# Expert tiles of a routed feed-forward: bias read at the expert's address, no marker ahead of a scatter, scatters unrolled

### What does this kernel compute?

```python
xf = x.reshape(N, D)                                   # N = 4096, D = 128
logits = jnp.einsum('nd,ed->ne', xf, Wg)
top_logits, top_idx = jax.lax.top_k(logits, 2)
top_w = jax.nn.softmax(top_logits, axis=-1)
h = jax.nn.gelu(jnp.einsum('nd,ehd->neh', xf, W1) + b1[None], approximate=False)   # 512 hidden
all_out = jnp.einsum('neh,edh->ned', h, W2) + b2[None]
selected = jnp.take_along_axis(all_out, top_idx[:, :, None], axis=1)
out = jnp.sum(selected * top_w[:, :, None], axis=1)
```

### What was edited?

VectorE no longer copies the expert's bias row (128 x 128) into a small ring three tiles ahead; the bias addition reads it from the full table at the expert's address and loads the expert's number for that itself. GpSimd no longer runs a small multiplication that raised a semaphore ahead of each scatter, and VectorE no longer waits for that semaphore, nor for that of the bias copy. GpSimd's loop over 56 scatters becomes straight code. The semaphore of the weight copies is now raised once a tile.

```diff
             def scatter(t, u):
                 until(pool, s["f_y"], t + 1)
-
-                pool.tensor_tensor(seen_p[:, 1 + u:2 + u], half[:, 0:1], half[:, 0:1], ALU.mult).then_inc(s["f_seen"], 1)
                 pool.indirect_dma_start(
                     Y, bass.IndirectOffsetOnAxis(ap=xt[:, u, D + 1:D + 2].bitcast(I32), axis=0),
                     ys[:, u, :], None, bounds_check=2 * NT * P - 1, oob_is_err=False).then_inc(s[f"f_sc{u}"], 16)
 
             for u in range(RING):
                 scatter(u, u)
-            with pool.Fori(1, TURNS) as k:
+            for k in range(1, TURNS):
                 for u in range(RING):
                     scatter(k * RING + u, u)
...
                 e = expert_of(dve, t)
                 until(dve, s["f_m1"], t - 3)
                 dve.tensor_copy(w1s[:, u % 4, :], w1T[:, bass.ds(e * HID, HID)]).then_inc(s["f_ws"], 1)
-                dve.tensor_copy(b2s[:, u % 4, :], b2_bc[:, bass.ds(e * D, D)]).then_inc(s["f_ws"], 1)
                 until(dve, s["f_xp"], t + 1)
                 dve.tensor_copy(xT[:, u % 4, :], (TA, TD)[u % 2][:, 0:P]).then_inc(s["f_xT"], 1)
 
             def gated(t, u, turn):
 
+                e = expert_of(dve, t)
                 until(dve, s["f_m2"], t + 1)
-                until(dve, s["f_ws"], 2 * t + 2)
-                until(dve, s["f_seen"], t - RING + 1)
                 until(dve, s[f"f_sc{u}"], 16 * turn)
-                dve.tensor_tensor(ys[:, u, :], (O, M)[u % 2][:, 0:D], b2s[:, u % 4, :], ALU.add).then_inc(s["f_yb"], 1)
+                dve.tensor_tensor(ys[:, u, :], (O, M)[u % 2][:, 0:D], b2_bc[:, bass.ds(e * D, D)], ALU.add).then_inc(s["f_yb"], 1)
                 until(dve, s["f_yb"], t + 1)
                 dve.tensor_scalar_mul(ys[:, u, :], ys[:, u, :], xt[:, u, D:D + 1]).then_inc(s["f_y"], 1)
...
             def up(t, u):
 
                 until(pe, s["f_xT"], t + 1)
-                until(pe, s["f_ws"], 2 * t + 2)
+                until(pe, s["f_ws"], t + 1)
                 until(pe, s["f_h"], 4 * (t - 1))
```

More of the change, by code:

```diff
@@ L160, in build @@
         seen_a = sb("seen_a", [P, 3])
-        seen_p = sb("seen_p", [P, 1 + RING])
         ve = sb("ve", [P, AHEAD, B])
@@ L254, in build @@
         xT = zT_all[:, moe_at + 4 * HID:moe_at + 4 * HID + 4 * P].rearrange("p (u t) -> p u t", u=4)
-        b2s = wraw[:, 4 * P:8 * P].rearrange("p (u d) -> p u d", u=4)
         meta = wmod_sb[0:1, XW:XW + 5 * FT].rearrange("p (i t) -> p i t", i=5)
@@ L276, in build @@
                  "tile meta padd "
-                 "f_seen f_xp f_xT f_ws f_m1 f_h f_m2 f_yb f_y o_v o_x "
+                 "f_xp f_xT f_ws f_m1 f_h f_m2 f_yb f_y o_v o_x "
                  + " ".join(f"f_xt{u} f_sc{u}" for u in range(RING)) + " " + " ".join(f"o_ld{c}" for c in range(NC)))
@@ L596, in _ @@
             pool.memset(kp[0:1, :, :], 0.0).then_inc(s["half_ok"], 1)
-            pool.memset(seen_p[:, :], 0.0)
             pool.wait_ge(s["half_ok"], 2)
```

### What does the profiler show before the change?

The page is one execution under the profiler, slowest core; times in us unless marked ns, Lnnn a source line. Parts: engine busy times, 40 slices in busy tenths (PEclk is TensorE's granted clock), DMA queues, the critical chain, the costliest instruction groups (busy, mean ns, idle before and its releaser), DMA issues.

```text
span 641.3 us, 15360 instructions
## 1 busy us (share of the span) xinstructions
PE 523.0 (82%) x3955; PEld 380.2 (59%) x3956; DVE 470.0 (73%) x1606; ACT 296.5 (46%) x843; POOL 368.5 (57%) x545
## 2 busy tenths in 40 slices
PE   5386959999899899899899999960249999999920
PEld 3143645666566566566566566540149999999920
DVE  7848846898789888898879878924526666666738
ACT  1142434666455555555445546521216656655610
POOL 2213334667468668768758648676716666656630
PEclk9687986999799798898889889975559999999975
DMA  9000170000001001001001001000122222222247
GB/s 301 25 9 8 34 280 9 18 17 11 10 18 35 18 18 35 18 19 34 19 9 42 18 14 39 18 29 13 60 72 60 68 62 69 69 62 65 64 151 254
DMA packets 33436, 34.81 MB, mean 54 GB/s; under 512 B 6253, under 2 KB 29264, under 8 KB 32992
## 3 DMA queue, kind: packets, MB, share of 16 engines
q1 hardware_dynamic: 24400, 23.10, 11.9%
q0 software_dynamic: 4320, 8.47, 3.8%
q10 hardware_dynamic: 4656, 2.53, 1.3%
HBM read 18.72 MB, written 11.61 MB: 47 GB/s over the span
## 4 chain that ended last, share of the span: by engine, by line
PE 41%; DVE 23%; POOL 16%; issue 15%; DMA 2%; ACT 1%; POOLq 1%; DVEq 0%; SPq 0%
PE S L1240 12%; POOL expert_out L726 11%; PE PA L1220 6%; PE O L1259 5%; PE O L1256 4%; PE PV L1224 3%; POOL seen_p L725 2%; POOL expert_in L660 2%; DVE nst L965 2%; PE M L1302 2%; DVE Pm L879 2%; PE M L1269 2%; DVE sm L834 2%; DVE mx L827 2%; PE TA L1287 2%
## 5 line engine op out<-in xcount | busy, mean ns | idle before, releaser
L576 ACT ACTIVATE Pm<-S,smallt 128x128 f32<-128x128 f32 x284 | 80.9, 368 | 75.7 <-PE S L1394 75.7
L1240 PE MATMUL S<-qeo,kT 32*128 32x256 f32 x512 | 96.5, 421 | 14.2 <-DVE Pm L879 14.2
L879 DVE TENSOR_TENSOR Pm<-S,cst 128x512 f32<-128x512 f32 x128 | 82.3, 681 | 18.3 <-PE S L1240 18.1
L726 POOL DMA_INDIRECT expert_out<-kp,state x71 | 73.8, 1040 | 36.4 <-issue 36.4
L1240 PEld LDWEIGHTS S<-qeo,kT 32*128 32x128 f32 x512 | 62.9, 193 | 51.3 <-issue 24.5
L1394 PE MATMUL S<-zT_all 128*128 128x128 f32 x568 | 77.0, 280 | 0.0
L1394 PEld LDWEIGHTS S<-zT_all 128*128 128x128 f32 x568 | 70.7, 196 | 0.3
L607 POOL TENSOR_TENSOR k<-ex,rk 128x256 f32<-128x256 f32 x32 | 20.2, 632 | 75.4 <-DVE rk L839 54.3
L1122 DVE COPY zT_all<-w1T 128x512 f32 x71 | 30.5, 430 | 39.2 <-PE S L1394 35.8
L1259 PE MATMUL O<-Pm,vs 128*17 128x128 f32 x1024 | 57.6, 300 | 0.0
L677 POOL TENSOR_TENSOR gg<-av,ps_ 128x256 f32<-128x256 f32 x32 | 23.3, 727 | 49.9 <-DVE av L867 49.0
(11 more groups left out here) (220 smaller groups left out, 1233.8 us busy)
## 6 DMA issues: line engine op xcount, KB each, us to landing
state<-expert_in SPq DMA_DIRECT2D x71, 65.0 KB
kp<-k SPq DMA_DIRECT2D x32, 112.0 KB, 2.1
x_all<-in_x_dram SPq DMA_DIRECT2D x8, 256.0 KB, 6.7
w1T<-in_W1T_dram SPq DMA_DIRECT2D x1, 2048.0 KB, 8.8
w2T<-in_W2T_dram SPq DMA_DIRECT2D x1, 2048.0 KB, 14.5
y_all<-expert_out SPq DMA_DIRECT2D x4, 512.0 KB, 5.2
w1T<-expert_out SPq DMA_DIRECT2D x4, 512.0 KB, 8.1
out_dram<-x_all ACTq DMA_DIRECT2D x8, 256.0 KB, 3.0
```

The costliest lines, as they stand in the source:

```text
L576: act.activation(hT[:, u % 2, k, :], S[u % 2][:, k * P:(k + 1) * P], ACT.Gelu, bias=smallt[:, bass.ds(e * 4 + k + SM_B1, 1)]).then_inc(s[" ...
L726: pool.indirect_dma_start(Y, bass.IndirectOffsetOnAxis(ap=xt[:, u, D + 1:D + 2].bitcast(I32), axis=0), ys[:, u, :], None, bounds_check=2 * ...
L879: dve.tensor_tensor(Pm[:, 4 * j:4 * j + 4, :], S[j % 2][:, :].rearrange("p (h i) -> p h i", i=P), mask, ALU.mult).then_inc(s["pm"], 1)
L1240: ins = pe.matmul(S[j % 2][:, half_ * 256:(half_ + 1) * 256], kT[r:r + 32, half_, :], qeo[r:r + 32, b % 2, half_, :, :], start=True, stop= ...
```

### How fast was the old version?

| what | value |
|---|---|
| time, median of 3 runs | 645.01 us (640.89 to 647.85) |
| the profiled execution's own time | 643.19 us |
| span of the profiled execution | 641.3 us |
| busy over the span: TensorE, VectorE, ScalarE, GpSimd | 523.0, 470.0, 296.5, 368.5 us |
| busy from 540 to 580 us: TensorE, VectorE, ScalarE, GpSimd | 40.00, 26.90, 23.74, 25.04 us |
| granted TensorE clock from 540 to 580 us, share of full speed | 1.00 |

### Faster or slower?

The edit cost 3.4% of the run time.

The changed kernel took 666.23 us (median of 4 runs, 662.49 to 667.12) where the kernel before took 642.95 us beside it: a ratio of 1.034 (95% interval 1.026 to 1.042), slower. Some executions of a kernel run at a lower granted clock and take longer; medians here take in all runs, ratios leave those executions out. The profiled execution took 665.82 us with a span of 664.0 us.

A forecast was written before the change was run, and what follows sets the result against it. The prediction took TensorE to set the expert stage's pace before, at 1.91 us a tile, and VectorE to lead after the change. Its terms were 645 + 13 - 2 = 656 us, range 642 to 669.

The forecast's parts named there:

- 2 us of gains that were taken off: 1 us for GpSimd's removed marker and unrolled scatters, and another 1 us for waits hidden beside the load.
- TensorE set the pace before: Expert stage: TensorE busy for all of 40.00 us, 1.91 us a tile, so lighter VectorE or GpSimd gives back little.
- VectorE's idle time of 0.55 us ahead of each weight copy: Expert stage, gate product's end to next weight copy: put down to TensorE, but looks like VectorE's own register load.
- A second load would cost what the first one does: Before VectorE's bias addition: the new load makes it start 0.96 us after the weight copy, instead of 0.72 us.
- the other side's strongest way: VectorE's sequencer runs ahead, hides the second load under two copies; TensorE sets the pace, 642 us; within 1% given 0.31.
- VectorE would then lead with 2.15 us a tile, 0.24 us more, 13 us in all: Expert stage loop: round of 0.96 + 0.33 + 0.86 = 2.15 us, TensorE waits; +13 us over 56 tiles, little in 15 unrolled.
- The bias copy's removal is worth 0.13 us of VectorE's time: VectorE's round in the expert stage: the bias copy's step to the next copy is only 0.13 us, since they overlap.

### Why was the prediction right, and where its size was off?

The main cause is VectorE's second load of the expert's number into a register, which the in-place read of the bias needs. With that load added to the old kernel and nothing else, the time rose to 673.34 us from 644.28 us; with the change but without the load, the bias always read at expert 0's address, it was 645.53 us.

The forecast was 11 us more, from 645 to 656 us, with VectorE in the lead because of this load. The time rose by 23.3 us, about twice as much; that it still fell below the forecast's upper bound of 669 us is owed to the width of the range. The spans of the two profiled executions differ by 22.7 us, 11.7 us more than forecast: the loop of the expert stage was sized 5.4 us too low (4), 4.4 us lie ahead of that stage (last paragraph), and 2 us of gains that were taken off do not show (1).

1. **TensorE set the pace before, so a lighter VectorE or GpSimd would give little: right.** The change without its load, with fewer operations on both engines, was as fast as the old kernel (ratio 0.998, 0.993 to 1.002). GpSimd's part alone, unrolled scatters without the marker, gave 1.002 (0.998 to 1.006). The 2 us that the prediction took off for GpSimd's part and for waits do not show in these comparisons.

2. **VectorE's idle time of 0.55 us ahead of each weight copy was its own register load, not a wait for TensorE: right.** In the changed kernel, where this idle time is as long (0.57 us), the pieces of VectorE's queue at the line of that load last 0.34 and 0.19 us right ahead of the copy at a loop edge. The trace names TensorE because the semaphore event of an "up" product came last; that product was several tiles old: by the order of the program, the one that the changed kernel's copy at 558.44 us waits for had ended at 551.3 us. The Trainium skill says in "Perfetto Trace Analysis", section "Sequencer Loop", that engine instructions are pushed into a queue while control instructions are executed by the sequencer itself. The trace agrees: the load counts as no busy time, and the next operation of the engine starts only behind it (the load's piece of 0.19 us ends at 553.64 us, the copy starts at 553.85 us).

3. **A second load would cost what the first one does, only partly hidden under the two copies: right.** The bias addition was forecast 0.96 us after the weight copy; it started 0.93 us behind it in the shorter rounds and 1.11 us in the longer ones (0.72 us before). Where 3 of 8 tiles load a second time and the others keep the number in a register, a round lasts 2.29 us with the load and 1.71 us without. This is also the answer to the other side's strongest way, that VectorE's queue runs ahead and hides the load: it does run ahead, the second load begins 0.14 us after the weight copy starts, but the load is longer than what is left to hide it: in the round of the changed kernel whose addition starts at 591.05 us, the activation copy ends at 590.55 us and the load's last piece at 590.73 us.

4. **VectorE would then lead with 2.15 us a tile, 0.24 us more, 13 us in all: the term was too small.** The stage grew by 18.4 us, and a turn of 8 tiles by about 2.6 us, 18.0 instead of 15.4 us. Two things were missing in the sum. The first three rounds of each turn take 2.30 us and not 2.15. And the round across the loop's edge takes 2.53 us, 0.42 us more than a short one, of which the chain has 0.41 us at the line of the loop (588.75 to 589.16 us); before, such a round of 2.23 us was made up for by rounds of 1.84 us, below TensorE's 1.91 us, but an engine that leads has nothing to make it up with. In the chain a longer round has two pieces of VectorE's queue more than a shorter one, which with the step behind each are 0.10 us at the head of the load and 0.09 us of a wait. Why the first three rounds have them was not tested; they are the tiles whose number was loaded for the weight copy in the turn before.

5. **The bias copy's removal is worth 0.13 us of VectorE's time: right in the rows, and it became worth something only because of the load.** The load added alone to the old kernel lengthened the stage by 30.0 us, the whole change by 18.4 us. The 11.6 us between them go with what else the change took away, whose parts were not put back one by one under the load: the copy's step of 0.13 us, and 0.09 us a round between the activation copy and the addition, ahead of which two waits were dropped. While TensorE led, the same removal was worth nothing.

Of the 22.7 us between the two profiled spans, 18.4 us lie in the expert stage. Another 4.4 us lie ahead of it, where the change does nothing of weight: in the runs of this study the first bias addition came at 475.5 to 485.0 us, at 476.4 us with GpSimd's part of the change alone and at 485.0 us with the load in 3 of 8 tiles, and the granted clock from 360 to 440 us, a mean over both of its levels, was 0.78 in the two executions that came latest (the changed kernel and the one with the load in 3 of 8 tiles) and 0.83 to 0.86 in the other four. So these 4.4 us are put down to differences between executions, which was not tested by itself.

### What carries over to other kernels?

A register load in an engine's own order costs that engine 0.4 to 0.6 us a time here (rounds of 2.11 and 2.29 us with it, of 1.71 us without), counts as no busy time, and shows as idle time that the trace may put down to another engine: compare how old the semaphore really is. Before a copy is replaced by a read at a register's address, ask whether the engine already holds that address; keeping it in its register for five of eight tiles took the loss from 3.4% to 0.6%. And when an engine with slack becomes the one that leads, its loop edges, waits and small copies get a price that they did not have.

### What did the runs show that was not expected?

VectorE sets the pace of the changed stage at a busy time of 21.32 us in 40.00 us, 53%, with TensorE shown busy for 39.63 us. The Trainium skill ("Perfetto Trace Analysis", section "Identifying the Most-Contended Engine") finds the bottleneck by the busy share, for VectorE among others. Here the measurement decides: the engine that led was busy for 53%, as register loads stand between its operations, while the weight loads of TensorE, which followed, were busy for 35.52 us of the 40.00. For TensorE the same section prefers the busy share of weight loads to that of matmuls, and the trace agrees: it fell from 39.68 to 35.52 us while matmuls stayed near 40.
